# A fused embedding, attention and feed-forward kernel: first and last pipeline steps reordered, two small matmul operands padded, a fill moved to VectorE

## What was changed

Four things change together. `schedule` calls `step` for ten middle steps alone, and five steps at either end are written out as `fill` and `drain` on every engine, with the pieces of the batches in an order of their own; the rows of waits that depended on the order moved from the pieces into the orders. The operands of the bias matmul get 128 rows in place of 3 (zeros in the rest), and the operand of the transposed maxima gets 128 columns in place of 16. The rows of ones in `k_stack` are filled by VectorE, at the head of its `fill`, and the copy of the second half of the first weights follows the bias split there, while the first half goes ahead of it. The causal mask is kept in bf16, and the wait for the quantised weights stands at batch 8 in place of batch 0.

```diff
-def schedule(step):
-    for i in range(BATCHES + STAGES - 1):
-        step(*(Batch(i - s) if 0 <= i - s < BATCHES else None for s in range(STAGES)))
+def schedule(fill, step, steps, drain):
+    fill()
+    for i in steps:
+        step(*(Batch(i - s) for s in range(STAGES)))
+    drain()
...
-        causal = sb("causal", [TT, SEQ])
+        causal = sb("causal", [TT, SEQ], BF16)
-        bias_parts = sb("bias_parts", [PARTS, 2, DIM], BF16)
-        bias_ones = sb("bias_ones", [PARTS, P], BF16)
+        bias_parts = sb("bias_parts", [P, 2, DIM], BF16)
+        bias_ones = sb("bias_ones", [P, P], BF16)
-        neg_max = sb("neg_max", [TT, 2, TILES, MAX_HEADS, 2], BF16)
+        neg_max = sb("neg_max", [TT, 2, TILES, P], BF16)
+        neg_parts = neg_max[:, :, :, MAX_ROW:MAX_ROW + MAX_ROWS].rearrange("p a t (h n) -> p a t h n", n=2)
...
         @block.gpsimd
-            for i in range(STACKS):
-                rows = k_stack[i][MAX_ROW:MAX_ROW + MAX_ROWS, :, :].rearrange("p (g j) n -> p g j n", j=MAX_HEADS)
-                ...
-                    pool.tensor_copy(rows[:, g:g + 1, :, 0:SEQ],
-                                     pick.broadcast_to([MAX_ROWS, 1, MAX_HEADS, SEQ])).then_inc(s_pick, 1)
...
         @block.scalar
             def norm2(b):
-                if is_first(b):
+                if b.n == BATCHES // 2:
                     act.wait_ge(s_ints, 2)
...
         @block.vector
+            dve.memset(bias_parts[:, :, :], 0.0).then_inc(s_pad, 1)
+            dve.memset(neg_max[:, :, :, :], 0.0).then_inc(s_pad, 1)
+            def picks(i):
+                rows = k_stack[i][MAX_ROW:MAX_ROW + MAX_ROWS, :, 0:SEQ].rearrange("p (g j) n -> p g j n", j=MAX_HEADS)
+                if i == 0:
+                    dve.wait_ge(s_const, 3)
+                    pick = head_pick[MAX_ROW:MAX_ROW + MAX_ROWS, :].rearrange("p (g j n) -> p g j n", g=1, n=1)
+                    dve.tensor_copy(rows[:, 0:1, :, :], pick.broadcast_to([MAX_ROWS, 1, MAX_HEADS, SEQ]))\
+                        .then_inc(s_pick, 1)
+                    dve.wait_ge(s_pick, 1)
+                    dve.tensor_copy(rows[:, 1:2, :, :], rows[:, 0:1, :, :]).then_inc(s_pick, 1)
+                else:
+                    dve.wait_ge(s_pick, 2)
+                    done = k_stack[0][MAX_ROW:MAX_ROW + MAX_ROWS, :, 0:SEQ]
+                    dve.tensor_copy(k_stack[i][MAX_ROW:MAX_ROW + MAX_ROWS, :, 0:SEQ], done).then_inc(s_pick, 1)
+
+            def hidden_weights(i):
+                dve.wait_ge(s_hx_mm, i + 1)
+                dve.tensor_copy(w_hx[:, i * DIM:(i + 1) * DIM], ps_s[:, i, 0:DIM]).then_inc(s_hx, 1)
...
-            bias_split()
-            merged_embedding()
+            def fill():
+                picks(0)
+                picks(1)
+                hidden_weights(0)
+                bias_split()
+                hidden_weights(1)
+                hidden_bias()
+                gate_max(b[0])
+                gated(b[0])
+                ...
+                norm1_moments(b[0])
+                latent_product()
+                query_weights()
+                weight_maximum(0)
+                gate_max(b[1])
+                ...
...
         @block.tensor
             def bias(to, row):
                 pe.matmul(to.rearrange("p (t n) -> p t n", t=TILES), bias_ones[:, 0:TT],
-                          bias_parts[:, row:row + 1, :].broadcast_to([PARTS, TILES, DIM]),
+                          bias_parts[:, row:row + 1, :].broadcast_to([P, TILES, DIM]),
                           start=True, stop=False, skip_group_check=True)
...
             def maxima_t(b, pair):
                 for t in range(TILES):
-                    mm = pe.transpose(max_t_view[:, t, 0:TT], neg_max[:, pair, t, :, :], ident_bf[0:TT, 0:TT])
+                    mm = pe.transpose(max_t_all[:, t, 0:TT], neg_max[:, pair, t, :], ident_bf[0:TT, 0:TT])
...
+            def fill():
+                embedding_product(0)
+                embedding_product(1)
+                embedding_bias()
+                hidden(b[0], 0)
+                hidden(b[0], 1)
+                pe.wait_ge(s_hid[1], 2)
+                logit(b[0], 0)
+                logit(b[0], 1)
+                pe.wait_ge(s_hid[0], 2)
+                embedding_rows(b[0])
+                pe.wait_ge(s_hx, 3)
+                merged_weights()
+                ...
+                norm_t(b[0])
+                pe.wait_ge(s_n1t, 1)
+                queries(b[0])
+                ...
+            def drain():
+                ...
+                scores(b[15], 2)
+                pe.wait_ge(s_max_row, 31)
+                shifted(b[14], 14, 2)
+                pe.wait_ge(s_yt, 29)
+                attend(b[14], 2)
+                shifted(b[15], 0, 2)
+                attend(b[14], 3)
+                ...
+            schedule(fill, step, range(5, 15), drain)
```

More of the change, by code:

```diff
@@ L228, in attention @@
         value_bank = bank_a[1]
+        b = [Batch(n) for n in range(BATCHES)]
         s_x = [sem(f"s_x{i}") for i in range(4)]
@@ L411, in third_part, with drain @@
                                    parts[:, side, 1, :, 0:SEQ], ALU.subtract).then_inc(s_part3[side], 1)
-            def step(p0, p1, p2, p3, p4):
[L414 to L423, removed]
+            def fill():
+                inverse_root(b[0], 0)
+                inverse_root(b[0], 1)
+                inverse_root(b[1], 0)
+                third_part(b[0], 1)
+                third_part(b[0], 0)
+                inverse_root(b[1], 1)
+                inverse_root(b[2], 0)
+                third_part(b[1], 1)
+                third_part(b[1], 0)
+                inverse_root(b[2], 1)
+                third_part(b[2], 1)
+                inverse_root(b[3], 0)
+                third_part(b[2], 0)
+                inverse_root(b[3], 1)
+                inverse_root(b[0], 2)
+                third_part(b[3], 0)
+                third_part(b[3], 1)
+            def step(p0, p1, p2, p3, p4):
+                inverse_root(p1, 0)
+                inverse_root(p1, 1)
+                inverse_root(p4, 2)
+                third_part(p1, 0)
+                third_part(p1, 1)
+            def drain():
+                inverse_root(b[14], 0)
+                inverse_root(b[14], 1)
+                inverse_root(b[11], 2)
+                third_part(b[14], 0)
+                inverse_root(b[15], 0)
+                third_part(b[14], 1)
+                inverse_root(b[15], 1)
+                third_part(b[15], 0)
+                third_part(b[15], 1)
+                inverse_root(b[12], 2)
+                inverse_root(b[13], 2)
+                inverse_root(b[14], 2)
+                inverse_root(b[15], 2)
+            schedule(fill, step, range(5, 15), drain)
         @block.scalar
@@ L588, in _, with fill @@
-            schedule(step)
+            def fill():
+                hidden(b[0], 0)
+                hidden(b[0], 1)
+                gate(b[0])
+                hidden(b[1], 0)
+                hidden(b[1], 1)
+                norm1(b[0])
+                norm_t(b[0])
+                gate(b[1])
+                first_part(b[0], 0)
+                latent(b[0])
+                second_part(b[0], 0)
+                first_part(b[0], 1)
+                rounded_weights(0)
+                second_part(b[0], 1)
+                hidden(b[2], 0)
+                hidden(b[2], 1)
+                rounded_weights(1)
+                value_rows(b[0])
+                norm1(b[1])
+                integer_weights(0)
+                norm_t(b[1])
+                gate(b[2])
+                first_part(b[1], 0)
+                latent(b[1])
+                second_part(b[1], 0)
+                first_part(b[1], 1)
+                integer_weights(1)
+                hidden(b[3], 0)
+                hidden(b[3], 1)
+                second_part(b[1], 1)
+                exponentials(b[0], 0, 3)
+                value_rows(b[1])
+                exponentials(b[0], 3, 1)
+                norm1(b[2])
+                exponentials(b[0], 4, 1)
+                norm_t(b[2])
+                exponentials(b[0], 5, 1)
+                gate(b[3])
+                exponentials(b[0], 6, 1)
+                first_part(b[2], 0)
+                exponentials(b[0], 7, 2)
+                latent(b[2])
+                exponentials(b[0], 9, 1)
+                first_part(b[2], 1)
+                exponentials(b[0], 10, 1)
+                second_part(b[2], 0)
+                exponentials(b[0], 11, 2)
+                second_part(b[2], 1)
+                attended(b[0], 0)
+                hidden(b[4], 0)
+                exponentials(b[0], 13, 3)
+                hidden(b[4], 1)
+                exponentials(b[1], 0, 1)
+                attended(b[0], 1)
+                exponentials(b[1], 1, 1)
+                value_rows(b[2])
+                exponentials(b[1], 2, 3)
+                norm1(b[3])
+                exponentials(b[1], 5, 3)
+                norm_t(b[3])
```

(290 more changed lines are left out.)

654 lines of the change are left out of this document (408 added, 246 removed).

## What the kernel has to compute

```python
# x: (16, 128, 250)
emb   = einsum('bnl,dl->bnd', x.T, w_emb) + b_emb           # 250 x 256 per batch
gates = softmax(relu(emb @ w1.T + b1) @ w2.T + b2)
h     = layernorm(emb + emb * gates) * gamma + beta
# attention, 16 heads of 16, latent keys and values of 128
n     = layernorm(h)
k_eff = (W_dq.T @ W_uq.T @ W_uk);  v_eff = W_uv.T @ W_o.T
c     = n @ W_dkv.T;               q = n @ W_dq.T @ W_uq.T
attn  = softmax(causal(q @ k_eff @ c.T / sqrt(16)))
h     = h + attn @ c @ v_eff
# feed-forward, quantised per tensor to 127 steps (needs the maximum over all batches)
h     = h + qlinear(gelu(qlinear(layernorm(h), w1, b1)), w2, b2)
```

## The kernel as it stood

| what | value |
|---|---|
| time, median of 3 runs | 564.62 us (562.93 to 566.29) |
| profiled execution: time, span | 563.15 us, 561.2 us |
| TensorE matmul busy (whole span) | 481.4 us, 86% |
| VectorE, ScalarE, GpSimd busy | 447.0, 325.6, 130.4 us |
| TensorE busy in 30 to 60, 60 to 90, 90 to 120 us | 22.67, 22.53, 28.43 us |
| TensorE busy in 150 to 400 us | 250.00 us |
| VectorE busy in 150 to 400 us | 224.60 us |
| TensorE busy in 400 to 430 us | 23.43 us |
| granted TensorE clock in 0 to 30, 30 to 60, 150 to 400 us | 0.72, 0.83, 1.00 |
| GpSimd casts into `k_stack` | six, one after the other, from 5.01 us for 12.26 us |
| VectorE casts of three bias rows of 512 | 1.90, 1.97, 1.97 us, the last at 15.59 us |
| VectorE multiply on the same rows at 17.59 us | 0.34 us |

### One profiled run, no edit

The page is one execution under the profiler, slowest core; times in us unless marked ns, Lnnn a source line. Parts: engine busy times, 40 slices in busy tenths (PEclk is TensorE's granted clock), DMA queues, the critical chain, the costliest instruction groups (busy, mean ns, idle before and its releaser), DMA issues. The chain is left out here.

```text
span 561.2 us, 12082 instructions
## 1 busy us (share of the span) xinstructions
PE 481.4 (86%) x3854; PEld 371.6 (66%) x3854; DVE 447.0 (80%) x1791; ACT 325.6 (58%) x661; POOL 130.4 (23%) x169
## 2 busy tenths in 40 slices
PE   3486787999999999999999999999897756883883
PEld 3364566787887878778787877878675633332883
DVE  5454595789989898898889889898986844999892
ACT  0222363968567575666767566676563544986950
POOL 9210220202211121211202121120310014400890
PEclk9597898999999999999999999999987996996997
DMA  8601653627164471724427163451836000000233
GB/s 257 226 0 32 81 73 41 85 31 114 36 80 70 46 104 23 104 52 63 84 31 113 31 86 59 56 100 19 111 53 63 1 2 0 0 2 0 64 121 109
DMA packets 38639, 36.81 MB, mean 66 GB/s; under 512 B 3861, under 2 KB 38066, under 8 KB 38578
## 3 DMA queue, kind: packets, MB, share of 16 engines
q1 hardware_dynamic: 37602, 35.00, 37.8%
q10 hardware_dynamic: 976, 1.05, 0.6%
HBM read 6.77 MB, written 4.10 MB: 19 GB/s over the span
## 5 line engine op out<-in xcount | busy, mean ns | idle before, releaser
L474 ACT ACTIVATE probs<-ps_t 125x375 f32<-125x375 f32 x256 | 118.4, 486 | 117.8 <-PE ps_t L1053 117.3
L400 POOL TENSOR_TENSOR rstd<-var_eps,minus_half 125x2 f32<-125x2 f32 x48 | 33.5, 699 | 252.4 <-DVE var_eps L798 162.1
L744 DVE CUSTOM_DVE_ANT_0 masked<-ps_s,causal 125x250 bf16<-125x250 f32 x256 | 91.2, 413 | 0.0
L740 DVE CUSTOM_DVE_ANT_0 masked<-ps_s,causal 125x125 bf16<-125x125 f32 x256 | 58.2, 283 | 29.3 <-PE ps_s L1024 29.3
L1049 PE MATMUL ps_t<-q_stack,k_stack 112*125 112x250 bf16 x256 | 72.9, 285 | 4.0 <-ACT probs L474 1.7
L1053 PE MATMUL ps_t<-diagonal,ident_bf 125*125 125x250 bf16 x256 | 70.3, 275 | 0.0
L956 PE MATMUL bank_a<-w_sb,hid_t 128*125 128x256 f32 x256 | 64.6, 398 | 0.0
L410 POOL TENSOR_TENSOR parts<-rest,parts 128x500 bf16<-128x500 f32 x32 | 35.2, 1100 | 116.6 <-ACT parts L498 116.6
L1023 PE MATMUL ps_s<-k_stack,q_stack 96*125 96x125 bf16 x256 | 48.6, 228 | 13.0 <-DMA k_stack<-parts 11.8
L1051 PE MATMUL ps_t<-q_stack,k_stack 112*125 112x125 bf16 x256 | 56.3, 220 | 0.0
L1069 PE MATMUL ps_y<-probs,values 125*32 125x250 f32 (+1 forms) x1024 | 55.2, 333 | 1.0 <-ACT probs L474 0.9
(11 more groups left out here) (161 smaller groups left out, 1014.5 us busy)
## 6 DMA issues: line engine op xcount, KB each, us to landing
q_stack<-parts SPq DMA_DIRECT2D x96, 128.0 KB, 4.2
k_stack<-parts SPq DMA_DIRECT2D x96, 128.0 KB, 5.1
out<-h SPq DMA_DIRECT2D x16, 250.0 KB
n_rows<-f_w_t SPq DMA_DIRECT2D x2, 1024.0 KB
x_sb<-x SPq DMA_DIRECT2D x2, 750.0 KB, 9.9
n_rows<-w_t ACTq DMA_DIRECT2D x1, 512.0 KB, 3.5
w_sb<-w_t SPq DMA_DIRECT2D x1, 512.0 KB
x_sb<-x SPq DMA_DIRECT2D x1, 375.0 KB, 8.7
```

What stands on the lines that cost most here:

```text
L474: act.activation(probs[g % 2][:, :, j, :], ps_t[0:TT, h % 2, 0:3 * TT], ACT.Exp, scale=HEAD_DIM ** -0.5).then_inc(s_exp, 1)
L740: dve.tensor_tensor_reduce(masked[:, j, 0:TT], ps_s[0:TT, 0, j * TT:(j + 1) * TT], causal[:, TT:SEQ], 1.0, LOWEST, ALU.add, ALU.max, score ...
L744: dve.tensor_tensor_reduce(masked[:, j, TT:], ps_s[0:TT, 1 + j // 2, j % 2 * SEQ:(j % 2 + 1) * SEQ], causal[:, :], 1.0, LOWEST, ALU.add, A ...
```

## A guess before measuring

TensorE was taken to bound the middle and latency both ends; 8 (padding, middle) + 7 (start) + 14.5 (orders) + 2 (padding, ends) = 31 us gained, hence 534 us, range 524 to 546.

## On the chip

Change in run time: -7.7%.

The changed kernel takes 523.44 us (518.92 to 527.46, four runs) against 565.25 us: 41.8 us faster, where 31 were forecast, just under the range of 524 to 546. The ratio is 0.923 with a 95% interval of 0.918 to 0.929; it leaves out the longest of the four runs, which was a slow one, over 1.5% above the shortest. The profiled execution took 526.14 us, its span is 524.4 us.

A forecast was written before the change was run, and what follows sets the result against it.

The forecast's parts named there:

- 7 from the start: At the start, TensorE waits until 19.96 us for weights; with the fill on VectorE, about 13 us: 7 us gained.
- 8 in the middle: Ten middle steps: whole tiles avoid the price of narrow operands, 0.8 us a batch, 8 us in all.
- 2 at the ends from padding: Six outer batches at both ends: they keep half of their padding gain, 2 us.
- 14.5 from the new orders: Both ends: TensorE idles 16 us from 30 to 120 us and 13 from 400 to 460; new orders close half, 14.5.
- the distances before and over it: Middle steps: step into bias matmul 0.09 us too long, bias matmul 0.12, two transposes of the maxima 0.10.
- The strongest way to the other side: VectorE's weight maximum blocks the engine awaiting the last weight load, and the drain's fixed orders meet late transfers: 568 us; slower 0.03.

## Afterwards

### Why the prediction was right in kind and short by 11 us

The forecast was 31 us: 7 from the start, 8 in the middle and 2 at the ends from padding, 14.5 from the new orders (31.5 when added up). The measured 41.8 us are, cut by kernels with one part each and by the end of the first part in the traces (41.6 us in all): 8.3 from moving the fill to VectorE, 11.4 from padding, 21.8 from the orders. Of the 10 us by which the sum fell short, 7.3 lie in the orders.

**The main cause of the outcome is the new orders at both ends.** The changed kernel without its padding takes 533.1 us, and the old kernel with the fill on VectorE 555.1, so the orders (with the bf16 mask and one moved wait, which were not run apart; the mask was also in the old kernel with the padding, whose ends gained nothing in its trace) are worth 22 us of the 41.8. They act where the profile before showed TensorE waiting: first steps 12.3 us, last steps 8.5, middle steps nothing, 241.60 us with either order.

**The term that failed is that one: "if the new orders close half" of the idle time at the ends, 14.5 us.** The idle time came out near it. Between the kernels with old and new orders, both without padding and both with the fill on VectorE, TensorE's idle time falls from 4.3 to 3.3 us before the first query matmul, from 13.7 to 5.0 from there to the middle steps, and from 18.4 to 13.9 in the last steps: 14.3 us. That is partly luck: the forecast halved 29 us of idle time in narrower windows, while these stages hold 36.4, of which the orders closed two fifths. What the forecast left out is that TensorE's busy time falls too, by 7.1 us net, with the same matmuls: 63.95 to 60.38 us in the first steps after the first query matmul and 82.35 to 78.34 in the last, with 0.5 us given back before. I took the busy time before as the price of the work, though the granted clock was 0.91 and 0.94 in those stages: around a wait of 3.46 us the clock fell to 1.2 GHz (granted 0.54 over the 4 us around its end), and 250 columns took 0.21 us in place of 0.11. With the old orders TensorE worked 10.9 us in the first of these stages and 8.5 us in the last at that pace; with the new orders, which close most of such waits, 3.6 us and none, at a mean granted clock of 0.97. Half of the differences, 3.7 and 4.3 us, is an estimate of what the clock cost, close to the 3.6 and 4.0 by which the busy time fell. Here a wait that was closed gave back its own length and the half-paced work around it.

**The waits and the clock belong together.** With useless matmuls in five waits of the old orders, so that the clock rose without any wait being closed, TensorE's useful busy time fell by as much (to 60.7 and 78.4 us), yet the two stages gained only 0.9 and 2.4 us, where the new orders gave 12.3 and 8.5, and the kernel took 554.8 us against 555.1 without them. In the first steps TensorE came to the first scores 3.7 us earlier, but their stacking transfers landed only 1.2 us earlier, and at the next scores nothing was left of that. A faster clock alone gave back less than half of the busy time that it saved, since the rest went into waits for the other engines and the transfers.

**Padding: right in kind and near in size, 8 us forecast in the middle and 2 at the ends, 8.9 and 2.5 measured.** With the padding taken out of the changed kernel the ten middle steps went back to exactly 241.60 us; with it alone in the old kernel they took 232.32 and the kernel 553.0. The forecast priced each narrow matmul by the distances before and over it. The matmul behind a bias also pays, 1.83 us before and 1.73 after for the same eight; with that a bias costs 0.09 + 0.13 + 0.10 = 0.32 us, and with only the bias padded the middle gained 0.33 for each. The maxima gave less than their distances: 2.3 us where 3.8 were read. TensorE's busy time fell by 3.0 us with them (234.97 to 231.93), and 0.8 of that went into waits, which the middle of the changed kernel has again (231.93 us busy of 232.69); the other 0.8 us that are missing stay open. Why a narrow operand costs this is not shown by a run, only that it does. The Trainium skill's page "TensorEngine Tiling (Array Packing)", Key Properties, states that a change of tiling mode drains TensorE; it gives no price. The 0.09 us ahead of each narrow operand fit that, though no trace names the mode of a matmul.

**The start: right, 7 us forecast, 7.7 measured** at the first hidden matmul with the fill on VectorE alone in the old kernel, 555.1 against 565.2 us for the whole, and the gain reached the middle steps whole. The bias split's casts fell from 1.9 to 0.41 to 0.57 us, its subtractions from 2.2 to 0.68, once GpSimd no longer cast beside them. In the changed kernel it goes the other way too: GpSimd's select that builds `ident` took 1.06 us beside VectorE's copies into `k_stack`, 0.29 in the kernel before. The page "SBUF — State Buffer" of the Trainium skill, Who interferes with whom, has VectorE and GpSimd block one another over a port pair that they share; the trace agrees with these durations.

**The strongest way to the other side did not come about.** It was that VectorE's weight maximum, ahead of the second batch's gate, would wait for the last weight load and block the engine. It started at 30.97 us right behind the copy before it, took 2.28 us and waited for nothing; the gate followed at 33.24, and the stage that holds both took 22.3 us against 25.3.

### What to carry to other kernels

Where TensorE works at a low granted clock around waits, its busy time can shrink with its waits: price a new order there by the idle time that it closes plus half of the busy time at 1.2 GHz that goes with it. Take that busy time from windows around each wait; the mean clock of a stage counts idle time too. Do not expect the same from filling the waits with useless work, which gave about 3.4 us here where the new orders gave 20.8. In a stretch that TensorE bounds, price a matmul of few rows or few columns by the distance between starts, from the matmul ahead to the end of the one behind, and pad it with zeros where its columns stay the same. Look at what GpSimd does beside a slow VectorE operation before taking its duration as its price.

### What the runs showed of the hardware beyond that

After the narrow operands were gone, the middle steps lost their even beat: each had taken 24.16 us, and in the changed kernel the ten take from 23.02 to 23.64. The one wait that TensorE's waits view names there, from 110 to 330 us, is the transfers' (us in all, times, longest):

```profile
PE ps_s L1331 <- DMA k_stack<-parts: 0.5, 3, 0.2
```

One kind of narrow operand stays in the changed kernel: the attention's groups of sixteen matmuls with 32 columns of weights. Ahead of one, 250 columns take 0.20 us (242.36 to 242.56) in place of 0.11. Whether it would pay to pad those was not tried.

The changed kernel also keeps a fall of the clock in its first steps. Around waits of 1.72 and 0.96 us, from 51.5 to 58.4 us, TensorE works 6.1 us at a granted clock of 0.51; half of that, about 3 us, is an estimate of what a closer order might still give there.

The feed-forward part, the same code in all, took 95.6 to 96.0 us in four of the profiled executions and 99.1 to 100.5 in three (the changed kernel, the one with narrow maxima, the one with filled waits). Between the changed kernel and the one before, 2.3 of the 4.8 us lie up to the last result (88.4 against 86.1 us from the start of the part to the start of its last residual sum), and the rest behind it, where only the last stores are under way. What sets it was not tried; it lies within the spread of the changed kernel's runs (518.9 to 527.5 us).
